# Retention with a mixture of experts: heads stacked in pairs on the partitions for scores and values, V moved by DMAs within SBUF, state product in diagonal tiles

### What does this kernel compute?

```python
# x is (2, 2048, 128); H = 8 heads of DH = 16; L = 4 layers
xn = layernorm(x)
x = x + attn(xn) + experts(xn)          # experts: top-1 of 8, capacity 641

def retention(x):                        # one per layer, after a layer norm
    Q, K, V = x @ Wq, x @ Wk, x @ Wv     # (B, S, H, DH); Q and K rotated
    att = einsum('bnhd,bmhd->bhnm', Q, K) * Dm      # Dm[n, m] = gamma_h ** (n - m), m <= n
    Y = einsum('bhnm,bmhd->bnhd', att, V)
    Y = (Y - mean(Y)) * rsqrt(var(Y) + EPS) * gn_scale + gn_bias
    return swish(x @ Wg) * Y @ Wo

for i in range(L):
    Yr = retention(layer_norm(X)) + X
    X = gelu(layer_norm(Yr) @ W1) @ W2 + Yr
```

### Which lines change?

- Scores: the weights of one product are now the keys of both heads of a pair, masked by head, 2 x 64 columns wide. The scores of one sub-block for both heads are then stacked on the 128 partitions; 32 products of 64 moving columns take the place of 32 of 128 moving columns. The queries are kept once, unmasked; the keys twice, masked.
- Values: one product over 128 partitions sums both heads. For this, V must lie on the partition half of its head. ScalarE copies V into `vtok` (by tokens), and four DMAs within SBUF, issued by ScalarE right behind that copy, bring it into `vpair`, in pieces of 16 floats; each DMA covers 64 partitions with 16 pieces each. 32 products take the place of 64. ScalarE's next copy of V waits for these DMAs, as do the values that use them.
- State product: four diagonal 32 x 32 tiles of the array, straight from `state`, take the place of products over 128 rows with `smask`. The mask by head and the decay are applied where the sums are read, which VectorE now does just ahead of the scan, at the end of the step before.
- The result of a step lies in one PSUM bank in place of two.

The matmul instructions in the trace are twice the products in the code, as each float32 product is issued as two passes.

```diff
-    c[:, BLOCKDEC:BLOCKDEC + P] = (feat[:, None] == feat[None, :]) * dec[:, None]
+    c[:, BLOCKDEC:BLOCKDEC + 32] = (feat[:, None] % 2 == np.arange(32)[None, :] // DH) * dec[:, None]
...
-        vpad = sb("vpad", [P, 2, GC, 2 * D])
-        qT = sb("qT", [P, 2, 3, GT])
-        kT = sb("kT", [P, 2, GT])
-        probs = sb("probs", [P, 4, 2 * GT // 2])
+        vtok = sb("vtok", [P, GC, D])
+        vpair = sb("vpair", [P, 2, SUBS, D])
+        qT = sb("qT", [P, GT])
+        kT = sb("kT", [P, SUBS, 2, HP])
+        probs = sb("probs", [P, 4, GT])
...
-        smask = sb("smask", [P, 4, 32, SUBS])
...
-        def y_bank(a):
-            return bank[3 + a]
+        y_bank = bank[3]
...
-            def scores(par, j):
-
-                for a in range(2):
-                    c = cols(2 * j + a, HP)
+            def scores():
+
+                for i in range(SUBS):
                     for r in range(4):
                         rows = cols(r, 32)
-                        last = pe.matmul(place(f"s{r}")[halves[a], cols(j)], kT[rows, par, c], qT[rows, par, 0:2, c],
-                                         start=True, stop=True, tile_position=(32 * r, HP * a))
-                        if j == GC - 1 and a == 1:
+                        last = pe.matmul(place(f"s{r}")[:, cols(i, HP)], kT[rows, i].rearrange("p m n -> p (m n)"),
+                                         qT[rows, cols(i, HP)], start=True, stop=True, tile_position=(32 * r, 0))
+                        if i == SUBS - 1:
                             last.then_inc(scores_psum[r], 1)
 
-            def earlier(par):
+            def values(par):
 
                 for i in range(SUBS):
                     for r in range(4):
-                        last = pe.matmul(y_bank(i % 2)[cols(r, 32), cols(i // 2, HP)], smask[:, r, :, i],
-                                         qT[:, par, 2, cols(i, HP)], start=False, stop=False,
+                        last = pe.matmul(y_bank[cols(r, 32), cols(i, HP)], vpair[:, par, i % 2 * GC + i // 2, cols(r, 32)],
+                                         probs[:, r, cols(i, HP)], start=i == 0, stop=False,
                                          tile_position=(0, 32 * r), skip_group_check=True)
                 return last
 
-            def values(par, pairs):
-
-                for j in range(GC):
-                    for m in range(2):
-                        for r in pairs:
-                            for a in range(2):
-                                last = pe.matmul(y_bank(a)[cols(r, 32), cols(j, HP)],
-                                                 vpad[halves[a], par, j, cols(2 * r + m, 32)],
-                                                 probs[halves[a], r, cols(2 * j + m, HP)], start=j == 0 and m == 0, stop=False,
-                                                 tile_position=(HP * a, 32 * r), skip_group_check=True)
+            def earlier():
+
+                for i in range(SUBS):
+                    for r in range(4):
+                        rows = cols(r, 32)
+                        last = pe.matmul(y_bank[rows, cols(i, HP)], state[rows, :, i], qT[rows, cols(i, HP)],
+                                         start=False, stop=False, tile_position=(32 * r, 32 * r), skip_group_check=True)
                 return last
 
-            def sums(par, a):
+            def sums(a):
 
                 for j in range(GC):
                     for r in range(4):
                         last = pe.matmul(place(f"kv{a}")[cols(r, 32), cols(j, 32)],
                                          qk[halves[a], j, P + 32 * r:P + 32 * r + 32],
-                                         padded_heads(vpad[halves[a], par, j, cols(r, HP)]),
+                                         vtok[halves[a], j, cols(r, 32)],
...
                     pe.wait_ge(kT_ready, n(0))
-                    pe.wait_ge(qb_ready, n(0))
+                    pe.wait_ge(q_ready, n(0))
                     for r in range(4):
                         free(f"s{r}", t)
-                    for j in range(GC):
-                        scores(par, j)
+                    scores()
...
                     need(pe, y_ready, n(-1))
-                    pe.wait_ge(probs_ready[1], n(0))
-                    values(par, (0, 1))
+                    pe.wait_ge(d_vpair[par], 64 * (t // 2 + 1))
                     pe.wait_ge(probs_ready[3], n(0))
-                    values(par, (2, 3)).then_inc(av_done, 1)
+                    values(par).then_inc(av_done, 1)
                 if sf:
                     free("w1a", t)
                     pe.wait_ge(x2T_ready, n(-2))
                     mm(place("w1a")[:, :], w1_all[:, layer_of(t - 2), 0:P], x2T[:, :]).then_inc(w1a_psum, 1)
                 if sa:
-                    pe.wait_ge(smask_ready, n(0))
-                    earlier(par).then_inc(inter_done, 1)
+                    pe.wait_ge(scanned, n(0))
+                    earlier().then_inc(inter_done, 1)
...
+            def pair_heads(par):
+
+                for m in range(2):
+                    for a in range(2):
+                        dst = vpair[cols(m, HP), par, cols(a, GC), :].rearrange("p j (r w d) -> p (j r) w d", w=2, d=DH)
+                        src = vtok[cols(a, HP), :, :].rearrange("p j (r w d) -> p (j r) w d", w=2, d=DH)
+                        act.dma_start(dst[:, :, m, :], src[:, :, m, :]).then_inc(d_vpair[par], 16)
...
+                    act.wait_ge(v_psum, n(1))
+                    need(act, kv_psum, n(0))
+                    if t >= 0:
+                        act.wait_ge(d_vpair[par], 64 * (t // 2 + 1))
+                    act.copy(flat(vtok), place("v")[:, :]).then_inc(v_ready, 1)
+                    if t == -1:
                         act.wait_ge(cleared, 3)
-                    act.wait_ge(v_psum, n(1))
+                    act.wait_ge(v_ready, n(1))
                     need(act, av_done, n(-1))
-                    act.copy(padded_heads(vpad[:, 1 - par].rearrange("p j c -> p (j c)")),
-                             place("v")[:, :].rearrange("p (r w d) -> p r w d", w=2, d=DH)).then_inc(v_ready, 1)
+                    pair_heads(1 - par)
...
-                    for a in range(2):
-                        src = y_bank(a)[:, 0:GC * HP].rearrange("p (j n) -> p j n", j=GC)
-                        dst = slice(a, 2 * GC, 2)
-                        act.copy(ysb[:, par].rearrange("p (j n) -> p j n", n=HP)[:, dst, :], src)
-                        last = act.activation(ysq[:, :].rearrange("p (j n) -> p j n", n=HP)[:, dst, :], src, ACT.Square)
-                    last.then_inc(y_ready, 1)
+                    act.copy(ysb[:, par, :], y_bank[:, :])
+                    act.activation(ysq[:, :], y_bank[:, :], ACT.Square).then_inc(y_ready, 1)
...
                     act.wait_ge(tq_psum, n(1))
-                    need(act, inter_done, n(-1))
-                    act.copy(qT[:, 1 - par, 2, :], place("tq")[:, :]).then_inc(q_ready, 1)
-                    act.activation(qT[:, 1 - par, 0, :], place("tq")[:, :], ACT.Copy,
-                                   scale=cst[:, HEADMASK:HEADMASK + 1]).then_inc(qa_ready, 1)
+                    need(act, inter_done, n(0))
+                    act.copy(qT[:, :], place("tq")[:, :]).then_inc(q_ready, 1)
                     act.wait_ge(tk_psum, n(1))
-                    act.copy(kT[:, 1 - par, :], place("tk")[:, :]).then_inc(kT_ready, 1)
-                    act.wait_ge(kv_psum, n(1))
-                    need(act, scanned, n(0))
-                    first = group_of(t + 1) % GC == 0
-                    act.copy(halfsums[:, :, 0], nothing[:, :] if first else state[:, :, SUBS])
-                    for a in range(2):
-                        last = act.copy(halfsums[:, :, 1 + a:1 + SUBS:2].rearrange("p v j -> p j v"),
-                                        place(f"kv{a}")[:, 0:P].rearrange("p (j v) -> p j v", v=32))
-                    last.then_inc(kv_read, 1)
+                    need(act, scores_psum[3], n(0))
+                    for m in range(2):
+                        last = act.activation(kT[:, :, m, :], place("tk")[:, :].rearrange("p (i n) -> p i n", n=HP),
+                                              ACT.Copy, scale=cst[:, HEADMASK + m:HEADMASK + m + 1])
+                    last.then_inc(kT_ready, 1)
...
+            def chain(t, n):
+
+                need(dve, scanned, n(0))
+                if group_of(t + 1) % GC == 0:
+                    if t == -1:
+                        dve.wait_ge(cleared, 3)
+                    nc.vector.tensor_copy(halfsums[:, :, 0], nothing[:, :])
+                else:
+                    nc.vector.tensor_copy(halfsums[:, :, 0], state[:, :, SUBS])
+                dve.wait_ge(kv_psum, n(1))
+                for a in range(2):
+                    last = tt(halfsums[:, :, 1 + a:1 + SUBS:2].rearrange("p v j -> p j v"),
+                              place(f"kv{a}")[:, 0:P].rearrange("p (j v) -> p j v", v=32),
```

(41 more changed lines are left out.)

### What did one profiled run look like?

The page is one execution under the profiler, slowest core; times in us unless marked ns, Lnnn a source line. Parts: engine busy times, 40 slices in busy tenths (PEclk is TensorE's granted clock), DMA queues, the critical chain, the costliest instruction groups (busy, mean ns, idle before and its releaser), DMA issues.

```text
span 715.0 us, 32997 instructions
## 1 busy us (share of the span) xinstructions
PE 644.1 (90%) x14236; PEld 513.7 (72%) x14236; DVE 503.9 (70%) x1530; ACT 384.3 (54%) x893; POOL 441.0 (62%) x424
## 2 busy tenths in 40 slices
PE   2787799869999889999999999999999999999764
PEld 1666577747877767777878788888888877887542
DVE  6697788811211558888888888888888888887541
ACT  4445566633243266656655666666566656666222
POOL 5267867701011377877777777777787777777440
PEclk9989999979999999999999999999999999999877
DMA  9920000023342000000000000000000000000001
GB/s 298 372 88 27 19 17 18 19 70 115 96 140 63 27 12 11 11 11 11 7 9 6 7 8 7 11 7 8 7 7 7 8 8 22 22 22 25 22 19 30
DMA packets 26849, 30.27 MB, mean 42 GB/s; under 512 B 3016, under 2 KB 21456, under 8 KB 26448
## 3 DMA queue, kind: packets, MB, share of 16 engines
q1 hardware_dynamic: 23344, 21.32, 9.4%
q0 software_dynamic: 3072, 6.82, 3.1%
q10 hardware_dynamic: 288, 0.01, 0.0%
HBM read 18.70 MB, written 9.45 MB: 39 GB/s over the span
## 4 chain that ended last, share of the span: by engine, by line
PE 54%; POOL 4%; issue 4%; ACT 2%; DVE 2%; DMA 0%; POOLq 0%; DVEq 0%; ACTq 0%
PE bank L412 29%; PE bank L407 7%; PE bank L538 6%; PE bank L527 4%; PE bank L518 3%; PE bank L548 2%; POOL rstd L1067 2%; PE bank L577 1%; POOL rs L1067 1%; ACT xhat L708 1%; DVE stats L851 0%; POOL rows_now L1111 0%; DVE res L820 0%; ACT hT L786 0%; DVE probs L820 0%
## 5 line engine op out<-in xcount | busy, mean ns | idle before, releaser
L1067 POOL TENSOR_TENSOR rstd<-vare,power 128x16 f32<-128x16 f32 x64 | 187.4, 2929 | 21.9 <-DVE vare L984 18.4
L1067 POOL TENSOR_TENSOR rs<-ve,power 128x4 f32<-128x4 f32 (+1 forms) x68 | 76.5, 1125 | 73.1 <-DVE ve L860 64.5
L708 ACT ACTIVATE xhat<-res,nmr,rs 128x128 f32<-128x128 f32 x256 | 106.8, 515 | 18.2 <-POOL nmr L1084 18.2
L412 PE MATMUL bank<-wqkv_all,xT 128*128 128x256 f32 (+1 forms) x512 | 101.0, 341 | 0.0
L412 PEld LDWEIGHTS bank<-wqkv_all,xT 128*128 128x128 f32 x512 | 76.8, 196 | 24.9 <-issue 17.0
L1137 POOL TENSOR_TENSOR qk<-rc,rs_ 128x256 f32<-128x256 f32 x104 | 74.2, 734 | 32.9 <-DVE rs_ L820 32.9
L820 DVE TENSOR_TENSOR probs<-bank,cst 128x512 f32<-128x512 f32 x128 | 79.4, 682 | 4.9 <-PE bank L518 4.8
L412 PE MATMUL bank<-x2T,w_all 128*128 128x512 f32 x128 | 75.8, 678 | 2.6 <-ACT x2T L767 1.9
L778 ACT COPY ysb<-bank 128x256 f32<-128x256 f32 x64 | 24.1, 376 | 99.5 <-PE bank L527 99.5
L538 PE MATMUL bank<-probs,vpad 64*32 64x64 f32 x4096 | 63.7, 221 | 2.8 <-issue 2.8
L412 PE MATMUL bank<-w_all,hT 128*128 128x128 f32 x512 | 64.2, 280 | 0.8 <-ACT hT L786 0.8
(11 more groups left out here) (107 smaller groups left out, 1289.3 us busy)
## 6 DMA issues: line engine op xcount, KB each, us to landing
e_room<-in_ew SPq DMA_DIRECT2D x16, 256.0 KB, 3.3
slot_x<-e_hT SPq DMA_DIRECT2D x8, 320.5 KB, 13.2
e_room<-slot_x SPq DMA_DIRECT2D x8, 320.0 KB
slot_y<-e_room POOLq DMA_DIRECT2D x8, 320.0 KB, 4.4
xin<-in_x SPq DMA_DIRECT2D x4, 512.0 KB, 6.3
out<-xin SPq DMA_DIRECT2D x8, 256.0 KB, 2.3
ropec<-in_rope_c SPq DMA_DIRECT2D x2, 512.0 KB, 8.7
ropes<-in_rope_s SPq DMA_DIRECT2D x2, 512.0 KB, 10.0
```

What stands on the lines that cost most here:

```text
L412: return pe.matmul(dst, lhsT, rhs, start=start, stop=stop)
L708: last = act.activation(row(dst, j), row(x, j), ACT.Identity, bias=nmr[:, j:j + 1], scale=rs[:, j:j + 1])
L1067: return nc.gpsimd.tensor_tensor(out, v, power[:, 0:v.shape[1]], ALU.pow)
```

### How fast was the old version?

| | |
|---|---|
| time, median of 3 runs | 717.56 us (717.12 to 717.61) |
| the profiled execution | 716.88 us, its span 715.0 us |
| TensorE matmul (PE) busy | 644.1 us, 90% of the span |
| TensorE weight load (PEld) busy | 513.7 us, 72% |
| VectorE (DVE) busy | 503.9 us, 70% |
| GpSimd (POOL) busy | 441.0 us, 62% |
| ScalarE (ACT) busy | 384.3 us, 54% |
| mean granted TensorE clock | 0.969 of full speed |
| all DMA packets | 26,849, 30.27 MB |

### Did it help?

The kernel now needs 17.8% more time.

The changed kernel takes 843.28 us (842.49 to 851.53) against 717.59 us in the same session: 1.1775 times as long, 95% interval 1.17 to 1.1849. It is slower by 125.7 us; about 60 were forecast.

The account below looks back on a forecast made before the run. TensorE was taken to set the pace; its block changes summed to about nothing, and a new wait of about 1.9 us in 32 steps added 61 us, giving 778 us, likely between 738 and 845; chance of slower 0.87.

Parts of the forecast that it names:

- TensorE sets the pace, and the slack ahead of the second transposes is under 0.3 us: From the pipeline's fourth step TensorE's blocks set a 16.4 us step; xhat2 ended at 487.27, its transposes began at 487.53.
- Four issues take 2.1 to 2.4 us, 1.9 us of wait in 32 steps, 61 us: ScalarE's four DMA issues between V's copy and xhat2 make TensorE wait about 1.9 us in each step: +61 us.
- A full queue: If the DMA queue fills with 4,096 packets of 64 bytes, later issues take longer: the range's upper end, 845 us.
- Scores lose 0.7, values save 0.2, the state product saves 0.6 us: about nothing: TensorE's blocks per step: scores 1.21 to 1.95 us, values save 0.2 against 1.89, state product falls to perhaps 1.1.
- VectorE's and ScalarE's passes are off the path: VectorE and ScalarE lose passes (product of state and mask, one query copy), off the path; no size given.
- The transfers have most of a step to land: The DMA transfers have most of a step, about 16.4 us, to land; no loss was counted for them.
- The rival (673 us): Issues don't hold ScalarE, scores stay 1.21 us, values and state product near 0.95 and 1.2: 1.4 us less a step; chance of faster 0.10.

### Why was the prediction right in its mechanism and wrong in its size?

**The main cause.** The change puts four DMA issues on ScalarE between its copy of V and the normalisation for which TensorE's second transposes wait. With these issues moved to SyncE, and all data, packets and matmuls as changed, the kernel took 713.38 us in place of 843.28. With the issues alone added to the old kernel it took 864.37 in one run, against 715.53. So the issues account for the whole loss, in three parts, from the traces of the changed kernel and of the version with SyncE's issues (spans 841.9 and 715.1, apart by 126.8 us):

- TensorE's waits for the normalised rows: 96.8 against 18.6 us, 78.2 us;
- TensorE's busy time with the very same 12,188 instructions: 688.6 against 651.4 us, 37.2 us, at a mean granted clock of 0.909 against 0.963;
- one wait at the start, behind four issues that held ScalarE for 15.06 us: 13.3 against 1.2 us, 12.1 us.

The sum is 127.5 us.

**"TensorE sets the pace, and the slack ahead of the second transposes is under 0.3 us": right.** In one step of the changed kernel the issues held ScalarE for 2.84 us, and TensorE stood still for 2.81 us. A step took 16.5 us before, not 16.4, which changes no term.

**"Four issues take 2.1 to 2.4 us, 1.9 us of wait in 32 steps, 61 us": the failed step.** This term was the whole forecast loss, and the runs gave 127.5 us in its place. One part of it was too small, one was absent, and one stood in the wrong place.
- An issue of 1,024 packets took a median of 0.70 us here. The estimate took 0.53 to 0.61 from issues at the start of the kernel: 2.8 us a step, not 2.1 to 2.4. TensorE's waits came to 78.2 us, not 61, and in 30 steps, not 32. With 64 packets, in the old kernel, an issue still took 0.62 us against 0.75 with 1,024, so the smaller part of it hangs on the packets.
- The clock was left out. After 22 of the 30 waits the values ran at a clock of 0.50 to 0.65, and in one such step the first FFN product ran at 0.56 on average. The same value instructions took 1.93 us in such a step, and 1.10 us in one of the eight steps that kept the full clock. By busy time that is 37 us, the largest thing missing. By the section "What's actually happening" of "TensorE: Matmul & The Clock Gate" in the Trainium skill, the throttled clock is the default and activity releases it; the trace agrees, with 1.00 ahead of the wait, 0.50 behind it and 1.00 again at the state product. Why eight waits of the same length were not followed by the fall stays open.
- A full queue was named as the upper end. Much longer issues came at the start alone, where four took 15.06 us while SyncE's large loads ran; in each of the last 29 steps with issues the four took 2.6 to 2.8 us. The forecast range ended at 845 us and held the time, but by luck: the reason given for its upper end was not the one that brought the time there.

**"Scores lose 0.7, values save 0.2, the state product saves 0.6 us: about nothing": right as a sum, by the luck of two misses that cancel.** From start to start, scores went from 1.13 to 1.94 us (0.8 lost, 0.7 forecast). They hang on the weight columns: with 64 in place of 128 (the scores of one head of each pair left out) and the same instructions and moving columns, the block fell to 1.09 us. Four row groups working side by side on 128 columns give 16 rounds of 0.122 us, the estimate made from the second FFN product. The Trainium skill says in "TensorE: Matmul & The Clock Gate", section "LDWEIGHTS (loading the stationary operand)", that a load of 32 rows takes as long as one of 128, as its columns count; the block agrees, with 1.94 us for 16 rounds, 0.121 us each, of loads of 32 rows. The values, at full clock, went from 1.81 to 1.03 us, 0.8 saved and not 0.2. The estimate measured them by the old state product, whose 1.67 us in the one step read included a hole, in which TensorE ran nothing for a part of the block: its median over the 32 steps before was 1.29 us, and in the trace with the issues added to the old kernel a block took 1.28 us. For the same reason the state product saved next to nothing (1.23 us after). These are the lines that begin the next blocks, from which the times from start to start are read, in the kernel before (behind the scores at 482.81 and the values at 488.06):

```profile
483.94 2.02 PE L412 MATMUL bank<-wqkv_all,xT 128*128 128x128 f32 x12
...
489.87 1.12 PE L412 MATMUL bank<-x2T,w_all 128*128 128x512 f32 x2
```

The version with SyncE's issues came to 0.9959 of the kernel before, but that ratio holds a further cost of about 10 us, told next. Without it that version took 0.9817 of the kernel before. Of the steps behind the experts its quickest, from score block to score block, took 16.03 us against 16.09 before, so in a step without holes the sum is near zero. The gain of 1.8% lies in steps with fewer or shorter holes and at the end of the kernel; its cause is not shown.

**"VectorE's and ScalarE's passes are off the path": right for what they lose, wrong for the order.** VectorE's busy time fell by 24.4 us, and no time saved by it showed. But its scan now stands ahead of the read of the variances, and TensorE's second FFN product, which reuses their bank, waited 0.33 us for it. With the variances read first, the version with SyncE's issues went from 713.38 us (0.9959 of the kernel before) to 703.47 us (0.9817).

**"The transfers have most of a step to land": right.** They landed a median of 3.3 us after their issue, in steps of 16.5 us or more.

**The rival (673 us)** asked for ScalarE not to be held. With the issues on SyncE that was so. The values fell to 1.10 us, but the scores did not stay at 1.21 us, the state product did not halve, and the gain was 2 us and not 45 (14 us with the variances read first).

### What carries over to other kernels?

A DMA issue is an instruction of the engine that makes it: here 0.7 us with 1,024 packets, and in the old kernel 0.75 us, or 0.62 with a sixteenth of the packets. Ahead of an operation that TensorE waits for, four of them in each step cost 130 us over the kernel; on SyncE, which had little else to do, they cost nothing that showed, so look for what stands behind the issue in program order before choosing the engine. Price a new TensorE wait with the clock behind it, and take a block's duration from several steps, as one step can hold a hole.

### What did the runs show of the hardware that was not expected?

- The clock can fall behind a wait of 2.4 to 3.4 us, but did not behind each. In the old kernel with the issues added, the typical wait was 3.35 us: in all 30 steps that waited, the values ran at a mean clock below 0.7, in one step the 128 value instructions took 3.02 us against 1.89 before, and the mean granted clock of the execution was 0.891. In the changed kernel, with waits of 2.8 us, it was 22 steps of 30, and 0.909. With 64 packets an issue in the old kernel, with waits of 2.4 us, it was 23 of 30, and 0.922.
- Packets of 64 bytes within SBUF took little time each, but much for what they carry. These are lines of the page of the changed kernel (packets, MB, share of 16 engines): ScalarE's queue, nearly all of it these packets, and SyncE's:

```profile
q10 hardware_dynamic: 133408, 8.40, 11.3%
q1 hardware_dynamic: 23344, 21.28, 8.1%
```

  That is 0.113 x 16 x 841.9 us / 133,408 = 11.4 ns each, 5.5 bytes per ns of one engine. In the same way SyncE's packets come to 46.7 ns for 912 bytes on average, 19.5 bytes per ns. The Trainium skill ("DMA: Bandwidth & Descriptors", section "Why small descriptors are slow (HBM only)") exempts transfers between SBUF addresses from the penalty for small packets. By time per byte these rows do not bear it out for packets of 64 bytes, and the measurement decides; here the transfers landed in time, so it cost the kernel nothing that showed.
- While another engine's large loads are under way, an issue of 1,024 packets held its engine for up to 9.5 us (four took 15.06); with 64 packets the longest of the whole execution took 1.5 us.
